# The end of a four-layer kernel: rows chosen in two halves, the first gathers moved beside the last attention, and scatter products over pairs of experts

### Which function is being tuned?

```python
logits = jnp.einsum('bsh,eh->bse', x, Wg)
Sm = jnp.swapaxes(jax.nn.softmax(logits, axis=-1), 1, 2)
G, I = jax.lax.top_k(Sm, K)                                   # K = 64 tokens for each batch and expert
ex = jnp.take_along_axis(x[:, None, :, :], I[..., None], axis=2)
h1 = jax.nn.gelu(jnp.einsum('bekh,ehf->bekf', ex, W1) + b1[None, :, None, :])
out = jnp.einsum('bekf,efh->bekh', h1, W2) + b2[None, :, None, :]
out = G[..., None] * out
new_x = jnp.zeros_like(x).at[jnp.arange(b)[:, None, None], I].add(out)
```

### Which lines change?

- The rows are chosen in two halves of 128 (16 batches each). The gates of the first half are turned before the last stage but one (E of batch 30) and the search is interleaved with its steps on VectorE; the lists, and the product that spreads the bias b2, come before the last stage (E of batch 31). The second half is chosen while the first group of experts runs.
- GpSimd issues the first 32 gathers, those of the first group, ahead of its part of the last stage. TensorE and ScalarE turn three of the first four sets of gathered rows between steps of attention of batch 31, and the fourth behind it.
- In the later groups the turning of the next group's rows stands ahead of the scatter products of this one.
- A scatter product spans two experts on 128 partitions: in the column of an odd expert the two batches change places, so each batch has the lower 64 partitions in one expert of a pair and the upper 64 in the other. One product of 128 partitions takes the place of two of 64; the bias is added in two instructions of 64 partitions for each expert.
- The groups are written out, where there was a loop on each engine, and buffers in the arena change places.

```diff
+        PAIRS_FREE = {"c_added": 2, "out_gone_0": 1, "out_gone_1": 1}
+        HALF = [slice(h * CAP, h * CAP + CAP) for h in range(2)]
+
+        def half_rows(h):
+            return pa[0:R, 1, 0:256] if h == 0 else pb[0:R, 0:256]
+
+        def half_lists(h, kind):
+            bank = pa[:, 0, :] if h == 0 else pd[:, 0, :]
+            return bank[:, kind * R:kind * R + R]
+
+        def tensor_rows(pe, h):
+            pe.wait_ge(S("b_gate"), B // HALVES * (h + 1))
+            for t in range(T):
+                mm = pe.transpose(half_rows(h)[:, t * P:t * P + P], gate_p_all[:, t, h * R:h * R + R], ident[:, :])
+            mm.then_inc(S("rows_turned"), 1)
+
+        def tensor_lists(pe, h):
+            pe.wait_ge(S("listed"), 2 * h + 2)
+            for kind in range(2):
+                mm = pe.transpose(half_lists(h, kind), g_twice[0:R, h, kind, :], ident[0:R, 0:R])
+            mm.then_inc(S("lists_turned"), 1)
+
+        def tensor_b2(pe, i):
+            if i:
+                pe.wait_ge(S("b2_spread"), i)
+            mm = pe.matmul(pa[:, 1, :], ones_row[:, :], b2_row[:, i * 512:i * 512 + 512], start=True, stop=True)
+            mm.then_inc(S("b2_turned"), 1)
...
+        CHOOSE_STEPS = 1 + 3 * (CAP // 8)
+
+        def vector_half(v, h):
+
+            n = [h * CHOOSE_STEPS]
 
             def link(ins):
                 n[0] += 1
                 ins.then_inc(S("dve_choose"), 1)
                 v.wait_ge(S("dve_choose"), n[0])
 
-            v.wait_ge(S("rows_turned"), 1)
-            R = ROWS
+            v.wait_ge(S("rows_turned"), h + 1)
+            link(v.tensor_copy(g_rows[0:R, h, :], half_rows(h)))
+            left = g_rows
+            for k in range(CAP // 8):
+                yield
+                top = slice(8 * k, 8 * k + 8)
+                link(v.max(g_val[0:R, h, top], left[0:R, h, :]))
+                link(v.max_index(g_at[0:R, h, top], g_val[0:R, h, top], left[0:R, h, :]))
+                link(v.match_replace(g_left[0:R, h, :], g_val[0:R, h, top], left[0:R, h, :], -1.0))
+                left = g_left
+            yield
+            for kind, got in enumerate((g_at, g_val)):
+                v.tensor_copy(g_twice[0:R, h, kind, :].rearrange("p (b s) -> p b s", b=2),
+                              got[0:R, h, :].unsqueeze(1).broadcast_to([R, 2, CAP])).then_inc(S("listed"), 1)
+            yield
+
+        CHOSEN = 12
+        PAIRS = B // 2 // HALVES
+        NUMBERS = 1 + 2 * HALVES
+
+        def vector_lists(v, h):
+            v.wait_ge(S("numbers"), NUMBERS)
+            v.wait_ge(S("lists_turned"), h + 1)
+            cols = slice(h * R // 2, h * R // 2 + R // 2)
+            pairs_of = slice(h * PAIRS, h * PAIRS + PAIRS)
+            lists = [half_lists(h, kind).rearrange("p (m b r q) -> p m b r q", b=2, r=NX // 2, q=2) for kind in range(2)]
+            rows_to = chosen_row[:, cols].rearrange("p (m r q) -> p m r q", r=NX // 2, q=2)
+            for side in range(2):
+                for q in range(2):
+                    v.tensor_tensor(rows_to[HALF[side], :, :, q], lists[0][HALF[side], :, side ^ q, :, q],
+                                    row_of_batch[HALF[side], pairs_of, :, q], ALU.add).then_inc(S("chosen"), 1)
+            for kind, dst in enumerate((spread_at, spread_gate)):
+                to = dst[:, cols].rearrange("p (m b r) -> p m b r", b=2, r=NX // 2)
+                for side in range(2):
+                    for b in range(2):
+                        v.tensor_copy(to[HALF[side], :, b, :], lists[kind][HALF[side], :, b, :, side ^ b]).then_inc(S("chosen"), 1)
+
+        def gpsimd_numbers(gp):
+            gp.wait_ge(S("x1_ready"), B)
+            gp.iota(token_ids[:, :], [[1, T * P]], base=0, channel_multiplier=0, allow_small_or_imprecise_dtypes=True)\
+                .then_inc(S("numbers"), 1)
             for h in range(HALVES):
...
+                for side in range(2):
+                    gp.wait_ge(S("numbers"), 2 * h + side + 1)
+                    gp.iota(row_of_batch[HALF[side], h * PAIRS:h * PAIRS + PAIRS, :, :],
+                            [[2 * T * P, PAIRS], [0, NX // 2], [T * P * (1 - 2 * side), 2]],
+                            base=(2 * PAIRS * h + side) * T * P, channel_multiplier=0, allow_small_or_imprecise_dtypes=True).then_inc(S("numbers"), 1)
+            gp.wait_ge(S("numbers"), NUMBERS)
+
+        def gpsimd_gather(gp, k):
+            g, m = divmod(k, NM)
+            if k >= NM:
+                gp.wait_ge(S("c_turned"), 2 * (k - NM) + 2)
+            h = k // PAIRS
+            if k % PAIRS == 0:
+                gp.wait_ge(S("chosen"), CHOSEN * (h + 1))
+                gp.wait_ge(S("xn4_gone"), 32 * PAIRS * (h + 1) + 1)
+            written = xn4_d[0:2 * PAIRS * (h + 1)]
+            for e in range(NX):
+                c = k * NX + e
+                gp.indirect_dma_start(x_rows[m][:, e, :], None, written.rearrange("b n e -> (b n) e"),
+                                      bass.IndirectOffsetOnAxis(ap=chosen_row[:, c:c + 1], axis=0)).then_inc(S(f"c_rows_in_{m}"), 16)
+
+        def row_bank(g, m, i):
+            return pa[:, i, :] if g == 0 or m % 2 else pd[:, 2 + i, :]
+
+        def tensor_turn(pe, g, m):
+            pe.wait_ge(S(f"c_rows_in_{m}"), 16 * NX * g + 16 * NX)
+            back = 1 if g == 0 else 2
             for i in range(2):
...
+                if m >= back:
+                    pe.wait_ge(S("c_xsel"), GRP * g + 2 * (m - back) + i + 1)
+                for e in range(4):
+                    mm = pe.transpose(row_bank(g, m, i)[:, e * P:e * P + P], x_rows[m][:, 4 * i + e, :], ident[:, :])
+                mm.then_inc(S("c_turned"), 1)
+
+        def scalar_turn(act, g, m):
             for i in range(2):
...
+                act.wait_ge(S("c_turned"), GRP * g + 2 * m + i + 1)
+                act.activation(x_sel[:, 4 * i:4 * i + 4, 2 * m:2 * m + 2, :].rearrange("p e b s -> p e (b s)"),
+                               row_bank(g, m, i).rearrange("p (e n) -> p e n", e=4), ACT.Copy).then_inc(S("c_xsel"), 1)
+
...
+        def vector_spread(v, g, m):
+            k = g * NM + m
             if k >= NM:
-                gp.wait_ge(S("c_turned"), 2 * (k - NM) + 2)
+                v.wait_ge(S("c_scattered"), k - NM + 1)
+            for b in range(2):
+                for r in range(NX // 2):
+                    c = k * NX + b * (NX // 2) + r
+                    ins = v.tensor_scalar(spread[:, m, b, r, :], token_ids[:, :], spread_at[:, c:c + 1], spread_gate[:, c:c + 1],
+                                          ALU.is_equal, ALU.mult)
+            ins.then_inc(S("c_spread"), 1)
+
+        def vector_experts(v, g):
+            half = vector_half(v, 1) if g == 0 else iter(())
+            if g == 0:
+                v.wait_ge(S("chosen"), CHOSEN)
             for e in range(NX):
...
+                if e < NM:
+                    vector_spread(v, g, e)
+                if 2 <= e < 7:
+                    for _ in range(3):
+                        next(half, None)
+                r, q = divmod(e, 2)
                 v.wait_ge(S("c_y"), NX * g + e + 1)
-                v.tensor_tensor(y_exp[:, e, :, :], pa[:, e % 2, :].rearrange("p (m n) -> p m n", m=NM),
-                                b2_all[:, e, :].unsqueeze(1).broadcast_to([P, NM, E]), ALU.add).then_inc(S("c_yexp"), 1)
+                for side in range(2):
+                    y = v.tensor_tensor(y_exp[HALF[side], r, :, side ^ q, :],
+                                        pa[HALF[side], e % 2, :].rearrange("p (m n) -> p m n", m=NM),
+                                        b2_all[HALF[side], e, :].unsqueeze(1).broadcast_to([CAP, NM, E]), ALU.add)
+                y.then_inc(S("c_yexp"), 1)
+            assert next(half, None) is None
+            if g == 0:
+                vector_lists(v, 1)
...
         def tensor_experts(pe, g):
...
             pe.wait_ge(S("c_xsel"), GRP * g + GRP)
-
             pe.wait_ge(S("c_added"), NM * g + 2)
 
             def up(e):
                 for f in range(NF):
+                    if g == 0 and e == 0 and f == 3:
+                        pe.wait_ge(S("b_roff"), B)
                     if e:
                         pe.wait_ge(S("c_gelu"), NX * NF * g + NF * (e - 1) + f + 1)
                     pe.matmul(pd[:, f, :], w1[:, e, f * P:f * P + P], x_sel[:, e, :, :].rearrange("p b s -> p (b s)"),
...
             for e in range(NX + 1):
                 if e < NX:
                     up(e)
+                if g == 0 and e == 1:
+                    pe.wait_ge(S("b_pt"), H1N * B)
+                    tensor_rows(pe, 1)
                 if e:
                     down(e - 1)
+            if g == 0:
+                tensor_lists(pe, 1)
+            if g < NG - 1:
+                for m in range(NM):
+                    if m == 1:
+                        pe.wait_ge(S("c_yexp"), NX * g + NX)
+                    tensor_turn(pe, g + 1, m)
...
+                if g == 0 and m == 1:
```

(135 more changed lines are left out.)

26 lines of the change are left out of this document (9 added, 17 removed).

### What does the profiler show before the change?

The page is one execution under the profiler, slowest core; times in us unless marked ns, Lnnn a source line. Parts: engine busy times, 40 slices in busy tenths (PEclk is TensorE's granted clock), DMA queues, the critical chain, the costliest instruction groups (busy, mean ns, idle before and its releaser), DMA issues.

```text
span 2585.0 us, 45044 instructions
## 1 busy us (share of the span) xinstructions
PE 1995.3 (77%) x15068; PEld 1548.3 (60%) x15068; DVE 1998.8 (77%) x3422; ACT 1283.5 (50%) x2989; POOL 1428.3 (55%) x1104
## 2 busy tenths in 40 slices
PE   1357877888877888787788788888788787289999
PEld 0346666666666666666666666666666664157777
DVE  4888999989989998999999999899999852502221
ACT  1125555555555555555555555555555555033332
POOL 2666666666666665666666666666666510364310
PEclk8688899889899988989988988888988887589999
DMA  3000000000000000000000000000000000112210
GB/s 89 2 7 9 9 8 8 8 8 8 8 8 8 9 9 6 8 9 9 8 8 8 8 8 8 8 8 8 8 8 6 6 5 5 34 44 63 56 45 24
DMA packets 64565, 39.38 MB, mean 15 GB/s; under 512 B 9350, under 2 KB 60431, under 8 KB 64528
## 3 DMA queue, kind: packets, MB, share of 16 engines
q1 hardware_dynamic: 54238, 26.30, 3.6%
q0 software_dynamic: 4096, 8.40, 1.2%
q10 hardware_dynamic: 6194, 4.21, 0.6%
HBM read 26.31 MB, written 12.58 MB: 15 GB/s over the span
## 4 chain that ended last, share of the span: by engine, by line
POOL 32%; PE 25%; issue 19%; DVE 17%; ACT 5%; ACTq 1%; POOLq 0%; DVEq 0%; DMA 0%
POOL arena L649 10%; POOL arena L657 8%; PE pa L1296 4%; PE pd L1286 4%; DVE arena L629 4%; PE pb L1036 4%; POOL arena L461 4%; POOL arena L662 3%; POOL arena L629 3%; POOL arena L458 2%; PE pa L732 2%; DVE arena L525 2%; PE pd L1027 2%; DVE state L529 2%; PE pd L1024 2%
## 5 line engine op out<-in xcount | busy, mean ns | idle before, releaser
L751 PE MATMUL pa<-ident,arena 128*128 128x128 f32 x4096 | 545.9, 291 | 99.9 <-POOL arena L629 66.4
L751 PEld LDWEIGHTS pa<-ident,arena 128*128 128x128 f32 x4096 | 514.8, 205 | 122.7 <-POOL arena L629 79.9
L649 POOL TENSOR_TENSOR arena<-arena,neg_half 128x32 f32<-128x32 f32 x64 | 269.4, 4226 | 281.9 <-DVE arena L495 281.9
L1036 PE MATMUL pb<-ident,arena 128*128 128x128 f32 x1536 | 304.7, 313 | 138.2 <-ACT arena L931 84.2
L657 POOL TENSOR_TENSOR arena<-state,c_cross 128x448 f32<-128x448 f32 x128 | 241.6, 1908 | 226.6 <-DVE state L518 188.2
L1036 PEld LDWEIGHTS pb<-ident,arena 128*128 128x128 f32 x1536 | 194.6, 158 | 271.4 <-issue 172.9
L931 ACT ACTIVATE arena<-pb 128x384 f32<-128x384 f32 x512 | 253.9, 496 | 155.9 <-PE pb L1036 151.3
L629 DVE TENSOR_TENSOR arena<-arena 128x1024 f32<-128x1024 f32 x192 | 311.8, 1638 | 4.1 <-PE pa L751 3.3
L924 ACT ACTIVATE arena<-pd,arena 128x256 f32<-128x256 f32 x512 | 245.7, 480 | 0.0
L458 POOL TENSOR_TENSOR arena<-arena,eps_t 128x2 f32<-128x2 f32 x128 | 126.8, 991 | 213.4 <-DVE arena L490 125.8
L923 ACT ACTIVATE arena<-pd,arena 128x128 f32<-128x128 f32 x512 | 189.6, 370 | 37.7 <-DVE arena L811 36.6
(11 more groups left out here) (246 smaller groups left out, 4577.0 us busy)
## 6 DMA issues: line engine op xcount, KB each, us to landing
x_land<-in_L_attn_query SPq DMA_DIRECT2D x32, 128.0 KB, 2.1
arena<-in_L_attn_query SPq DMA_DIRECT2D x32, 128.0 KB, 2.1
x_scratch<-x SPq DMA_DIRECT2D x32, 128.0 KB, 1.8
xn_scratch<-xn_d SPq DMA_DIRECT2D x32, 128.0 KB, 1.8
arena<-x_scratch SPq DMA_DIRECT2D x16, 256.0 KB, 3.0
out_x<-arena SPq DMA_DIRECT2D x16, 256.0 KB, 2.4
w<-in_L_ffn_W ACTq DMA_DIRECT2D x1, 2048.0 KB
arena<-xn_scratch,arena POOLq DMA_INDIRECT x128, 2.5
```

The costliest lines, as they stand in the source:

```text
L649: g.tensor_tensor(of_tile(rnorm)[:, :, c], of_tile(ssq)[:, :, c], of_tile(neg_half)[:, :, c], ALU.pow).then_inc(S("a_rnorm"), 1)
L751: mm = pe.matmul(pa[:, t, c * P:c * P + P], wprod[:, k % NWP, j * 128:j * 128 + 128], ident[:, :], start=(j == 0), stop=(j == NH - 1))
L1036: mm = pe.transpose(pb[:, j * P:j * P + P], p_raw[:, s % 3, j * P:j * P + P], ident[:, :])
```

### What were the times without the change?

| | |
|---|---|
| time, median of 3 runs | 2605.27 us (2596.32 to 2612.04) |
| the profiled execution | 2586.84 us, span 2585.0 us |
| stage D of batch 31 ends | about 2206 us into the span |
| first indirect gather | 2233.35 us |
| first up product of the experts | 2277.94 us |
| busy: TensorE, VectorE, ScalarE, GpSimd | 1995.3, 1998.8, 1283.5, 1428.3 us |

### What did the forecast say?

Serial preparation behind the last attention, 72 us, sets the end; afterwards TensorE is the limit. First up product 53 us earlier, minus 2 for the second choice, plus 3 from turning: 54 us gained, so 2551 us, range 2534 to 2571.

### Faster or slower?

The edit saved 2.4% of the run time.

| | before | changed | ratio (95% interval) |
|---|---|---|---|
| first chip | 2606.97 us (4 runs) | 2542.52 us (2537.87 to 2545.55, 4 runs) | 0.9756 (0.9722 to 0.9791) |
| second chip | 2597.29 us (17 runs) | 2529.54 us (2525.89 to 2532.99, 6 runs) | 0.9739 (0.9715 to 0.9763) |

The kernel is 64.5 us faster on one chip and 67.8 us on another. The forecast was 54 us.

The account below looks back on a forecast made before the run.

Parts of the forecast that it names:

- serial preparation of the experts: Between last attention and first up product: choosing and 32 gathers cost 72 us on the path that sets the end.
- 32 gathers fit beside the attention: On GpSimd beside the last attention: 32 gathers take 40 us and fit within its about 48 us.
- the strongest way to the other side: Last attention: gathers three times slower, TensorE waits, 40 us become 120, end near 2630 us; chance of slower 0.02.
- counted as free: First half of the choice, about 11 us, moved into a stage with VectorE busy 18 of 60 us; no cost.
- 9 + 7 us: Costs: 9 us for turning rows, lists and bias ahead of last attention; 7 us for three row sets between its steps.
- scatter products over pairs of experts bring nothing: Scatter in each group: half as many products at twice the time, the same 14.3 us.
- 3 us gained by turning the next rows ahead of the scatter products: Three groups: hides waits of about 1 us at two places each; 3 us net after the bias gives back some.
- 2 us lost to the second choice of rows beside the first group: First group of experts: choosing the second half beside it costs 2 us.
- last attention of about 48 us: Last stage, batch 31: attention length taken as about 48 us, room for 40 us of gathers.
- what comes back in the last stages: Ahead of and within the last attention: 9 us of preparation plus 7 us of turning three row sets returns.

### Why was the prediction right in its mechanism and short in its size?

The main cause of the outcome is the serial preparation of the experts. Between the last attention and the first up product the kernel before spent 75.05 us, with TensorE busy for 15.5 of them; the changed kernel spends 4.70 us there. With the first 32 gathers and the turning of their rows put back behind the attention the kernel took 2571.65 us instead of 2529.54, so these two carry some 42 us of the gain (35.5 us by the traces from the store of batch 28 on).

Step by step, the windows of four traces of before (the second of them of its twin with three buffers elsewhere, on the second chip; the last two on a third chip) against two of the changed kernel:

| stretch | before | changed | mean difference | forecast |
|---|---|---|---|---|
| last store to first up product | 75.05, 75.04, 75.13, 75.11 | 4.70, 4.70 | -70.4 | -69 |
| store of batch 29 to that of 31 | 93.3, 102.8, 98.8, 98.8 | 111.4, 111.4 | +13.0 | +16 |
| first up product to end | 307.1, 307.1, 308.0, 308.0 | 306.3, 306.2 | -1.3 | -1 |
| store of batch 28 to the end | 535.9, 545.4, 540.8, 540.8 | 482.9, 481.5 | -58.5 | -54 |

- That 32 gathers fit beside the attention held: the last of them is out before its rows are asked for, and TensorE shows no wait for them. Gathers slowed threefold by the attention, the strongest way to the other side, did not come: they took 965 ns each where they took 954.
- The search of the first half of the rows was counted as free, and the work ahead of the last attention and between its steps at 9 + 7 us. The three sets of rows turned cost 4.5 us and not 7 (attention of 54.0 us without them, 58.5 with them). The stage that holds the search was not quite free of it: from 47.6 us in the mean it grew to 52.9 us, and to 49.4 and 50.1 us in two variants in which that stage is the same code. The forecast had looked at 60 us with VectorE busy for 18, which is more than the stage: that took 46.7 us in the same trace, with VectorE busy for 16.1.
- That scatter products over pairs of experts bring nothing held: with them put back to 64 partitions the stretch behind the first up product took 306.8 us against 306.2.
- Of the small terms behind the first up product only the difference held. Forecast were 3 us gained by turning the next rows ahead of the scatter products, what the bias in two instructions costs taken off, and 2 us lost to the second choice of rows beside the first group. In the opening pair of traces the second and third group take 75.9 us each where they took 76.6, so the turning gains 0.7 us in each: TensorE waited 0.96 us for the bias and 1.05 us ahead of the next up product, and now waits 0.61 and 1.0 us at these places. The last group takes 0.6 us more, as TensorE waits 1.48 us there for the bias, with no turning ahead of its scatter products. The first group, with the second choice beside it, takes 78.5 us as before, so that choice costs about the 0.7 us that the turning gains there. By these figures the first term is 1.5 us and the second 0.7: both were too large and nearly cancelled, which is luck. The waits (us in total, times, longest) behind the first up product, of the kernel before and then of the changed kernel:

```profile
PE pd L1286 <- ACT arena L1258: 4.2, 4, 1.1
PE pc L1314 <- DVE arena L1235: 3.8, 4, 1.0
PE pa L1226 <- DVE arena L1280: 1.6, 3, 0.6
PE pc L1363 <- DVE arena L1280: 1.5, 1, 1.5
```

The step that failed is an unspoken one: the sum took the last stages of one trace, with a last attention of about 48 us, for what they take in every execution. In that trace the attention of batch 31 took 46.6 us at a granted clock of 0.68; in three others 51.2, 51.2 and 54.4 us at 0.60, 0.60 and 0.56, with the same products. The mis-sized term is therefore what comes back in the last stages: forecast at 16 us, 18.2 us against the trace in hand, 13.0 us against the mean of four, of which 5.3 us are in the stage that holds the search and 7.7 us in the last attention. With it the tail gives 58.5 us and not 53 to 54.

What is left open: 58.5 us is still less than the 64.5 and 67.8 us between the medians. It is a mean over traces of several chips, and that matters. On the second chip there is one trace of each kernel, the twin of before and the changed one: there the tail is 64.0 us shorter (545.4 against 481.5 us), and the loop over the batches ahead of it ends 8.0 us earlier (2052.9 against 2044.9 us), though the change doesn't touch its instructions. 64.0 us lie inside the 61.6 to 74.0 us of that chip, so the tail may be the whole gain there. But the end of the loop varies by 7.4 us among three kernels of that chip whose loops have the same code and the same places (2044.9 to 2052.3 us), and one pair of traces can't tell whether the rest is in the loop. The new places of three buffers alone gave a ratio of 0.9994 (0.9975 to 1.0014), so they are at most a small part of it. What decides when the clock is granted in the last attention is open too, and the four traces of before are too few to say that their mean is the usual tail.

### What carries over to other kernels?

When one layer ends and the next needs a long serial preparation (a search, index lists, a row of small transfers), look for a split by which half of it can run beside the last stages of the layer before; the price is that those last stages get longer, here by 13 us for 70 taken away. Before packing small products into full ones, look at their starts: here two instructions over 64 partitions started within 0.01 us of each other, and such a pair took the 0.11 us of one over 128. And before a trace is used for a sum, compare it with the median of the runs: here it was 18 us faster (2586.84 against 2605.27), of which only 5 us show in the tail, against the mean of four traces. Traces to be subtracted from each other should come from one chip; the mean length of some long operation on VectorE or GpSimd, the same in both kernels, can show that they don't.

### What did the runs show of the hardware that was not expected?

- The same attention, 218 recorded products, took 46.6 to 54.4 us from one execution to the next. The granted clock of the stretch was 0.68 to 0.56. In one execution it rose from 1.2 to 2.4 GHz 20 us behind the first product; in another it rose after 5 us, fell back 3 us later, and rose again 38 us behind the first product. The order of the work ahead was the same.
- The same operations took different times on different chips, and not in one direction. VectorE's products of 128x1024 took 1645 to 1678 ns in the mean in four traces of the second chip and 1517 and 1538 ns in two of a third; GpSimd's operations of 128x448 took 1893 to 1921 ns on the second and 2010 and 2028 ns on the third. The kernel before took about the same on both: 2597.29 us against 2594.95 to 2599.84 us. Why is not shown.
- One gather of 64 KB landed 2.5 us behind its issue, beside attention as well as without it. The Trainium skill gives a fit for transfers from this queue in "DMA: Bandwidth & Descriptors", Anatomy of one DMA, SWDGE (gpsimd) path: 2.0 us plus bytes over 436e3 per us; for 65,536 bytes that is an estimate of 2.15 us, and these gathers take 0.35 us more. The pace of the gathers was set by GpSimd, 0.96 us busy and 0.30 us idle for each.
